# The query left unscaled: its sum of squares moves into the outputs' norm, in one core's gated delta rule with routed experts

### What does this kernel compute?

```python
q = q / jnp.linalg.norm(q, axis=-1, keepdims=True) / np.sqrt(DH)      # DH = 32, H = 16 heads
k = k / jnp.linalg.norm(k, axis=-1, keepdims=True)
def step(S, inp):                       # scan over L = 2048 tokens, B = 4
    k_t, q_t, v_t, beta_t, a_t = inp
    S = S * a_t[..., None, None]
    delta = (v_t - einsum('bhd,bhde->bhe', k_t, S)) * beta_t
    S = S + k_t[..., :, None] * delta[..., None, :]
    return S, einsum('bhd,bhde->bhe', q_t, S)
# ys: the outputs of all steps; EPS = 1e-6
ctx = ys * rsqrt(mean(ys**2, axis=-1) + EPS) * norm_w * silu(gate)
out = ctx.reshape(b, l, D_OUT) @ Wo.T + bo
```

### What does the change do?

q is copied from its projection straight into kq, without its norm. ScalarE squares it there with a factor of DH times the root of EPS, GpSimd adds these squares to the outputs' squares, and the TensorE sum that feeds the outputs' inverse norm takes the sum, so that the constant `eps6` is no longer a bias. The two sums over q's heads, their logarithms and exponentials, and the two scalings of q on VectorE are gone. k keeps its own tiles and its own sums. The gate's sigmoid is written into the tile of its product rather than a tile `sg` of its own. Memory banks of the projections are assigned anew in `TURNS`, small tiles are packed into one, and the order of the other work in each queue stays. In the diff, declarations, names of semaphores and waits at the end of the loop are left out.

```diff
                     chunk_to_outputs(NC - 1, 1)
                 if ahead:
                     take(pe, "xT_ready", 2)
-                    project("qk", 0, 0, 0)
-                    project("qk", 0, 0, 1)
+                    project("q", 0, 0, 0)
+                    project("q", 0, 0, 1)
                 if chain:
                     key_products(1, 0)
                     key_products(1, 1)
...
                     first_half_to_u(0, 0)
                 if ahead:
                     log_alpha(1)
-                    project("qk", 0, 1, 0)
-                    squares_sum(0)
+                    project("q", 0, 1, 0)
                 if chain:
                     first_half_to_u(0, 1)
                 if ahead:
-                    project("qk", 0, 1, 1)
-                    project("qk", 1, 0, 0)
+                    project("q", 0, 1, 1)
+                    project("k", 1, 0, 0)
                 if chain:
                     state_to_outputs(0, 0)
                 if after:
...
                 if late:
                     ranks()
                 if ahead:
-                    squares_sum(1)
                     take(pe, "lax_ready")
                     decays(0)
                     decays(1)
                 if chain:
                     state_to_u(1, 0)
                 if ahead:
-                    project("qk", 1, 1, 0)
+                    project("k", 1, 1, 0)
                 if chain:
                     state_to_u(1, 1)
                 if ahead:
-                    project("qk", 1, 1, 1)
-                    squares_sum(2)
+                    project("k", 1, 1, 1)
+                    squares_sum(0)
                     project("gate", 4, 0, 0)
                 if chain:
                     chunk_to_outputs(0, 0)
                 if ahead:
-                    squares_sum(3)
+                    squares_sum(1)
                     project("gate", 4, 0, 1)
                 if chain:
                     chunk_to_outputs(0, 1)
                 if ahead:
                     project("gate", 4, 1, 0)
                     project("gate", 4, 1, 1)
-                    take(pe, "kq_ready", 4)
+                    take(pe, "kq_ready", 2)
+                    take(pe, "q_ready", 2)
                     key_products(0, 0)
                     project("beta", 3, 0, 0)
                     key_products(0, 1)
...
                 take(act, name + "_full")
                 link(nc.scalar.activation(dst[:, 2 * n:2 * n + 2, :].rearrange("p k t -> p (k t)"), bank(name, n), ACT.Copy), name + "_ready")
 
+            def copy_q(hp):
+                if hp == 0:
+                    take(act, "kqd_ready", 2, free=2)
+                    take(act, "kkq_full", 2, free=2)
+                take(act, "q_full")
+                link(nc.scalar.activation(unit(kq, hp)[:, :, :, 1, :], per_chunk(bank("q", hp)), ACT.Copy), "q_ready")
+
+            def square_q(hp):
+
+                take(act, "o_sq_ready", free=2)
+                link(nc.scalar.activation(per_chunk(qq[hp][:]), unit(kq, hp)[:, :, :, 1, :], ACT.Square, scale=DH * math.sqrt(EPS)))
+
             def copy_and_square(n):
 
                 take(act, "kq_ready", free=2)
-                take(act, "qk_full")
-                nc.scalar.activation(qraw[n % 2][:], bank("qk", n), ACT.Copy)
-                link(nc.scalar.activation(qsq[n % 2][:], bank("qk", n), ACT.Square), "q_sq_ready")
+                take(act, "k_full")
+                nc.scalar.activation(qraw[n][:], bank("k", n), ACT.Copy)
+                link(nc.scalar.activation(qsq[n][:], bank("k", n), ACT.Square), "q_sq_ready")
 
             def inverse_norm(n):
 
-                r = qr[n % 2][:]
+                r = qr[n][:]
                 take(act, "ss_full")
                 link(nc.scalar.activation(r, bank("ss", n), ACT.Ln), "ss_read", hold=True)
-                nc.scalar.activation(r, r, ACT.Exp, scale=-0.5, **({"bias": lnq[:]} if n < 2 else {}))\
-                    .then_inc(s["q_r_ready"], 1)
+                nc.scalar.activation(r, r, ACT.Exp, scale=-0.5).then_inc(s["q_r_ready"], 1)
 
             def copy_decays(hp, p_next):
                 take(act, "G_full")
...
                 link(nc.scalar.activation(flat(unit(dec, hp)), flat(unit(dec, hp)), ACT.Exp), "dec_ready")
 
             def square_outputs(hp):
-                nc.scalar.activation(osq[hp], flat(unit(oT, hp)), ACT.Square).then_inc(s["o_sq_ready"], 1)
+                nc.scalar.activation(flat(unit(ctxT, hp)), flat(unit(oT, hp)), ACT.Square).then_inc(s["o_squared"], 1)
 
             def inverse_rms(hp):
                 r = qr[hp][:]
                 take(act, "rms_full")
-                link(nc.scalar.activation(r, bank("rms", hp), ACT.Ln, scale=1.0 / DH, bias=eps6[:]), "rms_read", hold=True)
+                link(nc.scalar.activation(r, bank("rms", hp), ACT.Ln, scale=1.0 / DH), "rms_read", hold=True)
                 nc.scalar.activation(r, r, ACT.Exp, scale=-0.5).then_inc(s["o_r_ready"], 1)
 
             def sigmoid(name, hp, dst):
...
                     copy_outputs(NC - 1)
                     square_outputs(0)
                     square_outputs(1)
-                if ahead:
-                    copy_and_square(0)
+                if chain:
+                    square_q(0)
+                    square_q(1)
+                if ahead:
+                    copy_q(0)
                 if after:
                     inverse_rms(0)
                     inverse_rms(1)
...
                 if after:
                     take(act, "ctx_raw", 2)
                 if ahead:
-                    inverse_norm(0)
-                    copy_and_square(1)
-                    copy_and_square(2)
+                    copy_q(1)
+                    copy_and_square(0)
                 if late:
                     take(act, "d_ready")
                     nc.scalar.activation(lt[:, 3], lt[:, 2], ACT.Exp).then_inc(s["e_ready"], 1)
                 if ahead:
-                    inverse_norm(1)
                     copy_decays(0, 1 - p)
                     copy_decays(1, 1 - p)
                 if after:
...
                     norm_tokens(y, y, rstd, nmr, "zn_ready")
                 if ahead:
                     pair_decays(0)
-                    copy_and_square(3)
+                    copy_and_square(1)
                     pair_decays(1)
-                    inverse_norm(2)
-                    inverse_norm(3)
-                    take(act, "gate_used", free=1)
-                    link(sigmoid("gate", 0, sg[:]), "gate_ready")
-                    take(act, "gate_used", free=1)
-                    link(sigmoid("gate", 1, sg[:]), "gate_ready")
+                    inverse_norm(0)
+                    inverse_norm(1)
+                    take(act, "ctx_ready", 2, free=4)
+                    link(sigmoid("gate", 0, flat(unit(silu[1 - p], 0))), "gate_ready")
+                    link(sigmoid("gate", 1, flat(unit(silu[1 - p], 1))), "gate_ready")
                 if after:
                     take(act, "norm_ready")
                     norm_tokens(xfw, x1, rstd, nmr, "xf_ready")
...
                 link(nc.gpsimd.tensor_tensor(kqd[c][:], kq[:, :, c], eg[:, :, c * C:(c + 1) * C].unsqueeze(2).to_broadcast([P, G, 2, C]),
                                              ALU.mult), "kqd_ready")
 
+            def add_q_squares(hp):
+
+                take(pool, "o_squared")
+                link(nc.gpsimd.tensor_tensor(osq[hp], flat(unit(ctxT, hp)), qq[hp][:], ALU.add), "o_sq_ready")
+
             def pairs_times_beta(c, j):
 
                 take(pool, f"pairs_in{j}", PAIRS_IN)
...
                         take(pool, "kt_ready")
                         link(nc.gpsimd.tensor_tensor(kd[c][:], kd[c][:], dec[:, :, c * C + C - 1:c * C + C].to_broadcast([P, G, C]),
                                                      ALU.mult), "kd_ready")
+                if after:
+                    add_q_squares(0)
+                    add_q_squares(1)
                 if ahead:
                     take(pool, "la_ready")
                     nc.gpsimd.tensor_copy(lax, la[:].unsqueeze(3).to_broadcast([P, TB, H, DH])).then_inc(s["lax_ready"], 1)
...
                     pairs_times_beta(1, 1)
                 if ahead:
                     take(pool, "eg_ready", 2)
-                    take(pool, "kq_ready", 4)
+                    take(pool, "kq_ready", 2)
+                    take(pool, "q_ready", 2)
                     decay_k_and_q(0)
                     take(pool, "beta_ready", 2)
                     pairs_times_beta(0, 0)
...
                 take(dve, "Sd_ready")
                 link(v.tensor_tensor(S[:], Sd[:], su[:], ALU.add), "S_ready")
 
-            def scale(n):
-
-                j, hp = divmod(n, 2)
+            def scale(hp):
+
                 take(dve, "q_r_ready")
-                link(v.tensor_tensor(unit(kq, hp)[:, :, :, 1 - j, :], per_chunk(qraw[n % 2][:]), per_chunk(qr[n % 2][:]), ALU.mult), "kq_ready", hold=(n == 1))
```

(47 more changed lines are left out.)

### What does the profiler show before the change?

The page is one execution under the profiler, slowest core; times in us unless marked ns, Lnnn a source line. Parts: engine busy times, 40 slices in busy tenths (PEclk is TensorE's granted clock), DMA queues, the critical chain, the costliest instruction groups (busy, mean ns, idle before and its releaser), DMA issues.

```text
span 3599.1 us, 140793 instructions
## 1 busy us (share of the span) xinstructions
PE 3056.9 (85%) x59368; PEld 2336.8 (65%) x59368; DVE 2835.6 (79%) x12375; ACT 1312.0 (36%) x2520; POOL 1907.8 (53%) x2903
## 2 busy tenths in 40 slices
PE   5889898989988989899989989888899999546774
PEld 4667666667776767677667667666677777434443
DVE  1678787788887888888888788778888888857897
ACT  2233333333333333333333333333333333225664
POOL 1455554555555554555545455555555555415887
PEclk9899899999999999999999999999999999768887
DMA  3655555555555665555565555555565555735774
GB/s 111 120 113 107 97 120 119 111 111 110 113 107 107 120 119 107 108 107 107 110 120 119 108 111 109 112 102 116 119 119 108 109 110 102 151 123 116 129 125 70
DMA packets 341830, 404.78 MB, mean 112 GB/s; under 512 B 22976, under 2 KB 285760, under 8 KB 340688
## 3 DMA queue, kind: packets, MB, share of 16 engines
q1 hardware_dynamic: 324560, 362.07, 49.8%
q0 software_dynamic: 16640, 33.71, 5.1%
HBM read 323.97 MB, written 75.93 MB: 111 GB/s over the span
## 4 chain that ended last, share of the span: by engine, by line
DVE 49%; PE 38%; issue 7%; ACT 3%; POOL 1%; ACTq 1%; DMA 0%; SPq 0%; DVEq 0%; POOLq 0%
PE work L426 11%; DVE uk L1111 10%; DVE Ut L1108 10%; PE work L532 3%; DVE stats L1066 3%; DVE nt L1062 3%; PE work L542 3%; DVE kq L1124 2%; PE uk L466 2%; PE kkq L458 2%; DVE ve L1071 2%; DVE delT L1113 2%; PE work L519 2%; PE work L443 2%; PE uq L486 2%
## 5 line engine op out<-in xcount | busy, mean ns | idle before, releaser
L940 POOL TENSOR_TENSOR pairs<-pairs,beta 128x240 f32<-128x240 f32 (+14 forms) x1920 | 861.6, 489 | 852.3 <-DMA pairs<-pair_rows 852.2
L426 PE MATMUL work<-xT,w_sb 128*128 128x256 f32 x5120 | 1296.2, 402 | 10.0 <-issue 7.6
L426 PEld LDWEIGHTS work<-xT,w_sb 128*128 128x128 f32 x5120 | 978.0, 198 | 183.5 <-issue 39.9
L1111 DVE TENSOR_TENSOR uk<-uk,Ut 128x120 f32<-128x120 f32 (+14 forms) x3840 | 706.4, 225 | 0.0
L1108 DVE TENSOR_TENSOR Ut<-pairs,uk 128x120 f32<-128x120 f32 (+14 forms) x3840 | 686.2, 214 | 1.1
L466 PE MATMUL uk<-kqd,S 32*32 32x32 f32 x8192 | 128.7, 203 | 140.0 <-issue 127.9
L524 PE MATMUL work<-wo_sb,ctxT 128*128 128x512 f32 x512 | 239.9, 612 | 8.5 <-POOL ctxT L959 6.1
L951 POOL TENSOR_TENSOR kd<-kd,dec 128x512 f32<-128x512 f32 x64 | 67.9, 1083 | 335.2 <-DVE kd L1197 335.2
L756 ACT ACTIVATE qraw<-work 128x512 f32<-128x512 f32 x128 | 75.9, 593 | 461.9 <-DVE kq L1124 319.1
L466 PEld LDWEIGHTS uk<-kqd,S 32*32 32x32 f32 x8192 | 103.5, 114 | 181.1 <-issue 178.2
L1118 DVE TENSOR_TENSOR S<-Sd,su 128x512 f32<-128x512 f32 x64 | 44.0, 688 | 180.9 <-PE su L493 180.8
(11 more groups left out here) (232 smaller groups left out, 5964.3 us busy)
## 6 DMA issues: line engine op xcount, KB each, us to landing
pairs<-pair_rows SPq DMA_DIRECT2D x512, 480.0 KB, 8.3
xt<-in_x SPq DMA_DIRECT2D x66, 256.0 KB
pair_rows<-Ak SPq DMA_DIRECT2D x64, 256.0 KB, 2.3
x<-in_x SPq DMA_DIRECT2D x64, 256.0 KB, 11.9
out<-x SPq DMA_DIRECT2D x64, 256.0 KB, 3.6
wo_sb<-xs_rows SPq DMA_DIRECT2D x30, 258.0 KB
w_sb<-in_w_in SPq DMA_DIRECT2D x1, 5120.0 KB, 14.9
xs_rows<-w_sb SPq DMA_DIRECT2D x17, 258.0 KB, 2.4
```

Source lines behind the costliest of these rows:

```text
L426: mm = pe.matmul(w[:, half * BT:(half + 1) * BT], w_sb[:, f, j * D + hg * P:j * D + (hg + 1) * P], xT[:, f, :], start=(f == 0), stop=(f == ...
L940: ins = nc.gpsimd.tensor_tensor(a, a, beta[:, :, t:t + WID[t0]], ALU.mult)
L1111: link(v.tensor_tensor(uk[:, g, at + 1:at + 1 + n], uk[:, g, at + 1:at + 1 + n], Ut[:, g, 0:n], ALU.subtract), f"pairs_free{j}" if i and t ...
```

### How long did it take before?

| What | us |
|---|---|
| Time, median of 3 runs | 3594.3 |
| Lowest and highest | 3582.41, 3595.7 |
| The profiled execution: its own time | 3601.23 |
| The profiled execution: span | 3599.1 |
| Busy: TensorE (PE) | 3056.9 (85%) |
| Busy: VectorE (DVE) | 2835.6 (79%) |
| Busy: GpSimd (POOL) | 1907.8 (53%) |
| Busy: ScalarE (ACT) | 1312.0 (36%) |
| Chain that ended last: DVE, PE, issue | 49%, 38%, 7% |

### What was expected?

No engine alone was the limit: the chain alternates between VectorE and TensorE. A delay of 5.2 less a gain of 1.7 gave 3.5 us a block, over 31 blocks 108 us on 3594: 3700 us, range 3640 to 3745.

### Faster or slower?

The kernel now needs 7.0% more time.

The changed kernel takes 3839.64 us (median of 4 runs, 3834.53 to 3848.92) where the kernel before takes 3590.72 us in the same series: a ratio of 1.0701, with a 95% interval of 1.0675 to 1.0726. It is slower by 249 us.

The account below looks back on a forecast made before the run.

Parts of the forecast that it names:

- This step of the forecast: Block loop: outputs' sums wait for two GpSimd additions of 1.26 us each, issued behind kd's products, ending near 1562.0.
- the delay of the correction: TensorE's correction releasing the next solve moves by about 5.6 us, or 5 at best; 5.2 a block in the net.
- The sums' end: On TensorE, the second sum of the outputs' squares ends near 1563.0 where it ended at 1556.1, about 7 us later.
- What the q sum gives back by leaving the queue: TensorE no longer does the 1.29 us q sum ahead of the correction; a little idle issue time may vanish too.
- The gain of 1.7 us a block on VectorE: On VectorE's stretch behind the correction, two q scalings of 0.99 and 0.70 us leave the chain.
- The rival of the prediction: Slack later in TensorE's order absorbs GpSimd's wait; only VectorE's 1.7 us in 32 blocks show, 3540 us; over 0.5% faster: 0.07.

### Why was the prediction right in direction and too small in size?

The prediction was 3700 us, in a range of 3640 to 3745; the kernel took 3839.64 us, against 3590.72 before.

**The main cause.** The sums of the outputs' squares wait for two GpSimd additions that GpSimd issues only behind its products for kd, which in turn wait for VectorE. TensorE works its queue in order, stands idle for 6.2 us a block on average (5.4 to 6.9 us), and delivers everything behind the sums late: the alpha product and the correction that the next solve needs. Moving the two additions ahead of kd, with all else of the change kept, brought the kernel from 1.0701 of the time before to 0.9904. Putting such a wait into the old kernel alone brought that from 3584.98 to 3825.18 us, in one run. This step of the forecast, that the sums wait behind kd and hold up the next solve, was right, and the additions take 1.26 us each, as forecast.

The Trainium skill, page "PSUM — Partial Sum Buffer", section "Engine vs sequencer instructions", says that the queues of ScalarE, VectorE and GpSimd are strict first-in, first-out. The trace agrees: GpSimd was idle for 9.47 us up to 1557.05, the outputs' squares were ready at 1549.85, and the additions ran only behind kd.

**The step that failed: the delay of the correction, forecast at 5.2 us a block.** It measured 8.7 us (17.55 to 26.26 us from the first to the second transpose into delT of a block). Two things were missing.

1. The forecast priced TensorE's work behind the wait at its length before, as if the idle time had no effect on TensorE. After that idle time the granted clock was at its lower level, 1.2 GHz and not 2.4, as the sums started, in 32 of 32 blocks; before, in 1 of 32. From the start of the first sum to the end of the second it took 3.78 us and not 1.98, and the products up to the correction were partly slow too: the granted clock was 0.72 over 12 us of one block, in the first row below. With seven products put into the wait to keep TensorE busy, the 8 of 30 blocks that stayed at the full clock had the next solve 13.08 us after the transpose of the solve before it had ended, where the changed kernel has it after 16.28, so this is 3.2 us a block. (Of the longer sums, 0.3 us is a wait for the second addition: in those 8 blocks they took 2.28 us.)
2. The block of the kernel before that was read for the sum was itself a slow one: its solve started 8.2 us after the transpose, and the mean over the blocks is 7.6 us. The shift from the mean is larger by 0.6 us.

The row of the changed kernel, and that of the kernel before in the block that was read; each starts with the stretch in us and its length, and PEclk is the granted clock:

```profile
core 0: us, PE busy (x) PEld busy (x) DVE busy (x) ACT busy (x) POOL busy (x), PEclk, DMA share, GB/s
1557.00:1569.00 12.00, 8.57 (x144) 5.92 (x148) 2.56 (x7) 4.66 (x9) 5.23 (x5) 0.72 0.95 179
```

```profile
1557.00:1564.00 7.00, 7.00 (x148) 5.39 (x140) 3.68 (x10) 2.25 (x6) 5.57 (x5) 0.76 0.59 138
```

The forecast's sum puts the solve at 8.2 + 5.2 = 13.4 us, 0.3 us more than the 13.08 at the full clock, and 5.2 + 3.2 + 0.6 - 0.3 comes to the 8.7 measured.

That 13.4 is so near to 13.08 is in part luck. The block that was read ran partly at the half clock, as its row shows; in the 14 of 30 blocks of the kernel before that held the full clock from the sums to the solve, the solve started after 6.8 us. Between blocks at the full clock the solve thus moved by 6.3 us and not 5.2. The sums' end moved by 6.8 us, where the forecast had about 7. What the q sum gives back by leaving the queue, with some idle issue time, was put at 1.8 us and measured 0.5: from the sums' end to the solve it was 5.85 us before and 5.40 with the wait filled. The other 2.4 us of the 8.7 are the half clock, which takes 3.2 us a block in the changed kernel and took 0.8 here before.

The Trainium skill, page "TensorE: Matmul & The Clock Gate", section "Why this matters for your kernels", says that idle gaps between bursts of matmuls bring the clock back to the half rate. The trace agrees, with the 32 of 32 blocks. Filling one gap is not enough here: with 6.28 us of products in it, 22 of 30 blocks still fell to the half clock before the next solve.

**The gain of 1.7 us a block on VectorE, from the two scalings of q that are gone, was also mis-sized.** The part where they were, from the second transpose to the third, is shorter by 1.0 us. VectorE is busy for 2.5 us less there (24.6 to 22.1 us, averaged over 29 blocks): 1.6 for the scalings, and 0.9 for the routing's operations, which take as much less with the wait alone in the old kernel. But it idles 1.4 us more, 1.0 of it for TensorE's output projection, which now ends last: part of the saved time turned into a wait. In the changed kernel itself even the 1.0 us cannot be put down to the scalings: with the wait alone, and the scalings still there, this part was 1.5 us shorter than before. With the additions moved ahead of kd TensorE does not wait for them, and the whole period is 1.8 us shorter than before (96.6 to 94.8 us): 1.0 in this part and 0.8 in the first, where the q sum has left TensorE's queue. That the q sum makes the 0.8 was not tried by itself.

**The rival of the prediction** (the wait is absorbed further along, 3540 us) fell: the period is 7.9 us longer, so nearly all of the 8.7 us are still there at the end of a block.

The sigmoid written in place was not tried by itself.

**The range** was set around one price of the delay and left no room for a slower TensorE behind a long wait. With 3.5 us more on the delay (8.7 for 5.2) and 0.7 less gain, 31 blocks make 130 of the 140 us from 3700 to 3840.

### What carries over to other kernels?

When a step is handed to another engine, look up its place in that engine's queue before its length: with the same two 1.26 us additions the change cost 7% where they stood behind a product that waits, and gave a ratio of 0.9904 ahead of it, in a stretch where GpSimd was idle anyway. When TensorE is made to wait as long as here (5.4 us or more a block), price what stands behind the wait at the half clock, not at its length of before. And take the baseline of a sum from the mean over many blocks, not from the block that happens to be in the window.

### What did the runs show of the hardware?

The clock fell without idle time ahead of it, too. In the kernel before, it fell to the half between the outputs' sums and the next solve in 16 of 30 blocks, and in none of them does the trace show TensorE idle from the sums to the fall, or in the microseconds ahead of the sums. From the sums to the fall it ran mostly the short products of the alpha projection and the correction. Counted from the start of the sums, the next solve came after 9.5 us in these blocks and after 7.8 in the other 14. In the block that the forecast read, TensorE is busy for 12.00 of the 12.00 us up to 1557, as this row shows, and for 7.00 of the 7.00 us from there, in which the clock falls (0.76 in the row further up):

```profile
1545.00:1557.00 12.00, 12.00 (x311) 9.84 (x314) 11.85 (x71) 5.83 (x11) 1.74 (x7) 0.85 0.02 5
```

With seven products put into the wait of the changed kernel, TensorE ran 6.28 us of dense products through the gap, and the clock still fell in 22 of 30 blocks between the sums and the next solve, in 4 of them in a further idle stretch of 3.0 to 3.7 us or right behind it. That kernel's loop has 584 us at the half clock, where the kernel before has 447 and the changed one 814. What made it fall in some blocks and not in others was not tried.

The time that an operation saves can depend on what runs beside it. With the wait alone put into the old kernel, VectorE's work between the second and the third transpose of a block is unchanged, yet it is busy for 23.4 us there and not 24.6: the same operations, at another offset to GpSimd's. (0.9 us of the difference is in the routing's operations, 0.2 in the two scalings; that the offset is the cause was not tried by itself.) In the kernel before, a VectorE operation on 128x2 elements takes 2.27 us beside a GpSimd product of 2.34 us that starts just ahead of it, and 0.16 us without:

```profile
1508.30 2.34 POOL L931 TENSOR_TENSOR kqd<-kq,eg 128x1024 f32<-128x1024 f32 x1
...
1508.38 2.27 DVE L1062 SCALAR_TENSOR_TENSOR nt<-nt,ve 128x2 f32<-128x2 f32 x1
...
1511.08 0.16 DVE L1062 SCALAR_TENSOR_TENSOR nt<-nt,ve 128x2 f32<-128x2 f32 x1
```
